# Item 0's attention rows: loads moved to SyncE behind batch 3, split behind the sixth normalisation, 22 identity products at the start

### Which function is being tuned?

```python
xn = _layernorm(x)                                  # (8, 512, 256)
q, k, v = xn @ Wq + bq, xn @ Wk + bk, xn @ Wv + bv  # 16 heads of 16
qc = xn @ Wcq + bcq
kc, vc = ctx @ Wck + bck, ctx @ Wcv + bcv           # ctx (8, 1601, 128)
y = softmax(causal(q k^T / 4)) v + softmax(qc kc^T / 4) vc
x = x + tanh(g_xattn) * (y @ Wp + bp)
x = x + tanh(g_ffn) * ffn(_layernorm(x))            # 2 layers, top 2 of 6 experts, shared part
```

### Which lines change?

SyncE's loop over the batches is cut after three of them; there it issues the zero rows and item 0's 18 loads of rows, which ScalarE issued before during the sixth and seventh batch. GpSimd makes the `pow` of batches 4 and 5, waits until the sixth batch (number 5) is normalised, splits item 0's keys and queries, and makes the last two `pow` after that. TensorE makes 22 products of the 128x128 identity with itself, into a bank that batch 0 overwrites, before the first transposes.

```diff
--- before.py
+++ after.py
@@ -335,7 +335,13 @@
                                  ).then_inc(s_wr["v"], 16)
 
                 load_x(1)
-                with sp.Fori(0, B - 2) as b:
+                with sp.Fori(0, 3) as b:
+                    body(b, True, True)
+                first.load_zeros(sp)
+                for r in range(3):
+                    for h in range(2):
+                        first.load_rows(sp, h, r, QS, KS)
+                with sp.Fori(3, B - 2) as b:
                     body(b, True, True)
                 body(B - 2, True, False)
                 body(B - 1, False, False)
@@ -357,13 +363,15 @@
                 pool.wait_ge(s_xn, QT * 4 + 1)
                 first.clear(pool)
                 const.masks(pool)
-                for n in range(4, B):
+                for n in range(4, 6):
                     power(n)
-                pool.wait_ge(s_xn, QT * B + 1)
+                pool.wait_ge(s_xn, QT * 6 + 1)
                 pool.wait_ge(first.s_ld, 16 * 6)
                 first.split_keys(pool, first.K, 0)
                 pool.wait_ge(first.s_qld, 16 * 14)
                 first.split_queries(pool, first.Q, 0)
+                for n in range(6, B):
+                    power(n)
 
             @block.vector
             def _(dve):
@@ -478,17 +486,13 @@
                     act.wait_ge(s_out, NO * n + 1)
                     act.activation(ctxH[:, :], ctxr[:, :], ACT.Copy).then_inc(s_ctxH, 1)
 
-                def body(b, more, early=None):
+                def body(b, more):
                     seen = set()
                     for k, o in enumerate(outs):
                         if k == NSELF and more:
                             x_high(b + 1)
                         if k not in rank:
                             continue
-                        if early == 0 and rank[k] == 0:
-                            first.load_zeros(act)
-                        if early is not None and rank[k] in (0, 3, 6):
-                            first.load_rows(act, early, rank[k] // 3, QS, KS)
                         tile, cg, c0, n, bias = parts(o)
                         if o[3] not in seen:
                             act.wait_ge(s_wr[o[3]], 16 * b + 1)
@@ -504,10 +508,8 @@
                     weight_high(n)
                 ctx_high(0)
                 act.wait_ge(s_bias, 16 * 3 + 1)
-                with act.Fori(0, B - 3) as b:
+                with act.Fori(0, B - 1) as b:
                     body(b, True)
-                body(B - 3, True, 0)
-                body(B - 2, True, 1)
                 body(B - 1, False)
                 first.load_values(act, VS)
                 const.gates(act)
@@ -568,6 +570,10 @@
                                           cH[:, 1, :], cL[:, 1, :], True, True)
                         ins.then_inc(s_out, 1)
 
+
+                pe.wait_ge(const.s_m, 2)
+                for _ in range(22):
+                    pe.matmul(acc[NBANK - 1][:, 0:P], idf[:, :], idf[:, :], start=True, stop=True)
                 transpose_x(0)
                 with pe.Fori(0, B - 1) as b:
                     body(b, True)
```

### Where does the old version spend its time?

One profiled execution on the slowest core, in us unless ns is written; L12 is line 12 of the kernel. 1 busy time (PEld: TensorE's weight loads), 2 busy tenths in 40 slices (PEclk: granted clock), 3 DMA queues, 4 the chain that ended last, 5 costly groups with the idle time before them and its releaser, 6 DMA issues. The chain is left out here.

```text
span 2442.5 us, 55819 instructions
## 1 busy us (share of the span) xinstructions
PE 2330.3 (95%) x20454; PEld 1492.8 (61%) x20454; DVE 1847.0 (76%) x3107; ACT 1556.0 (64%) x3328; POOL 1079.7 (44%) x663
## 2 busy tenths in 40 slices
PE   7997999999999999999999999899999989999996
PEld 7984444444444444444444444587887868878785
DVE  6768999999999999999999997385434644544647
ACT  3431888888888888888888888653344424433442
POOL 0225756564647464646565651124224152332514
PEclk9996999999999999999999999888999999999998
DMA  7898565545454545454545430552344223312623
GB/s 249 327 317 158 100 103 78 92 75 90 76 91 76 88 79 88 82 86 84 86 84 84 86 60 13 181 185 76 104 131 133 81 73 107 100 65 87 190 80 109
DMA packets 172466, 272.01 MB, mean 111 GB/s; under 512 B 48276, under 2 KB 115064, under 8 KB 170808
## 3 DMA queue, kind: packets, MB, share of 16 engines
q1 hardware_dynamic: 158856, 231.81, 42.1%
q0 software_dynamic: 12288, 33.57, 4.5%
q10 hardware_dynamic: 1072, 3.23, 0.6%
HBM read 165.20 MB, written 101.98 MB: 109 GB/s over the span
## 5 line engine op out<-in xcount | busy, mean ns | idle before, releaser
L867 ACT ACTIVATE at_P<-at_ST 128x512 f32<-128x512 f32 (+4 forms) x2176 | 1091.4, 558 | 235.3 <-PE at_ST L910 189.5
L820 DVE TENSOR_REDUCE f_part<-at_R 128x2 f32<-128x804 f32 x1024 | 953.4, 990 | 45.9 <-PE at_R L898 27.7
L925 PE MATMUL at_OP<-at_P,at_V 128*32 128x256 f32 x8192 | 622.7, 384 | 3.5 <-ACT at_O L875 0.8
L910 PE MATMUL at_ST<-at_Q,at_K 64*128 64x512 f32 (+4 forms) x1428 | 324.7, 428 | 1.0 <-ACT at_P L867 0.9
L925 PEld LDWEIGHTS at_OP<-at_P,at_V 128*32 128x32 f32 x8192 | 173.1, 108 | 249.0 <-ACT at_P L867 183.0
L808 POOL TENSOR_SCALAR_AFFINE_SELECT at_P<-at_P 128x512 f32<-128x512 f32 x128 | 81.2, 634 | 497.2 <-ACT at_P L867 497.2
L898 PE MATMUL at_R<-at_K,at_Q 64*128 64x402 f32 x1344 | 272.6, 401 | 2.0 <-POOL at_Q L116 2.0
L910 PEld LDWEIGHTS at_ST<-at_Q,at_K 64*128 64x128 f32 (+1 forms) x1428 | 155.2, 181 | 127.1 <-ACT at_P L867 113.6
L817 DVE TENSOR_REDUCE f_mx<-at_R 128x2 f32<-128x256 f32 (+3 forms) x256 | 204.5, 820 | 34.8 <-PE at_R L891 29.0
L1056 POOL DMA_INDIRECT sorted<-c_XR,c_IDX x128 | 127.8, 998 | 231.4 <-DVE c_bcmp L1132 88.8
L1906 DVE TENSOR_TENSOR ex_ab<-ex_bank,ex_sg 128x256 f32<-128x256 f32 x148 | 62.7, 424 | 219.9 <-ACT ex_sg L1989 188.7
(11 more groups left out here) (252 smaller groups left out, 4543.8 us busy)
## 6 DMA issues: line engine op xcount, KB each, us to landing
f_kraw<-k_rows SPq DMA_DIRECT2D x372, 88.0 KB, 5.3
f_qraw<-q_rows SPq DMA_DIRECT2D x372, 64.0 KB, 2.8
expert_rows<-ex_rb SPq DMA_DIRECT2D x148, 128.0 KB
ex_xb<-sorted SPq DMA_DIRECT2D x72, 256.0 KB
v_items<-pj_vbuf SPq DMA_DIRECT2D x8, 2176.0 KB, 8.0
f_kraw<-k_rows SPq DMA_DIRECT2D x186, 88.1 KB, 5.7
k_rows<-pj_kpart SPq DMA_DIRECT2D x16, 800.5 KB, 4.2
sorted<-f_zero SPq DMA_DIRECT2D x74, 128.0 KB, 3.9
```

The source lines that it names most:

```text
L820: dve.tensor_reduce(part[:, :, p, q, c], buf[:, :, 0:XC], AX.X, ALU.max).then_inc(s_drain, 1)
L867: act.activation(Pt[(NKT * n + s) % NP][0:rows, h, c0:T], ST[(NST * n + s * G + h) % NB][0:rows, c0:T], ACT.Exp, scale=SCALE).then_inc(s_e ...
L910: pe.matmul(ST[t % NB][0:rows, c0:T], K[n % NU][half, p, keys], Q[n % NU][half, kind, p, c0:T], start=True, stop=True).then_inc(s_st, 1)
L925: ins = pe.matmul(OP[32 * h:32 * h + 2 * D, at], V[n % 2][0:rows, key_tile(s), h, :], Pt[(NKT * n + s) % NP][0:rows, h, at], start=s in (0 ...
```

### What were the times without the change?

| what | us |
|---|---|
| timed executions, median (lowest to highest) | 2442.22 (2440.08 to 2448.39) |
| the profiled execution's own time / its span | 2444.21 / 2442.5 |
| PE busy / DVE / ACT / POOL in the span | 2330.3 / 1847.0 / 1556.0 / 1079.7 |
| first products of the transposes / of batch 0 start at | 11.08 / 14.54 |
| `pow` of the 6th, 7th, 8th batch starts at | 106.48, 127.47, 150.10 |
| `v_items` write of batch 4 (counted from 0) is issued at | 122.09 |
| ScalarE's queue issues item 0's rows between | 121.6 and 159.2 |
| keys of item 0 split from / to | 169.23 / 183.92 |
| last product of `stage_project` ends at | 190.5 |

### Faster or slower?

The kernel needs nearly the same time, 0.41% more.

| | before | after |
|---|---|---|
| timed executions, median of 20 each, us | 2441.6 | 2451.89 |
| lowest, us | 2434.75 | 2442.82 |
| ratio, 95% interval | | 1.0041 (1.0029 to 1.0053) |
| the profiled execution's own time / its span, us | 2444.21 / 2442.5 | 2447.48 / 2445.7 |

The interval is 7 to 13 us above before. The profiled execution of after is 4.4 us faster than the median of its kernel, so its span shows too little of the loss; the stages inside it have to be compared. One execution of before took 2684.23 us and is left out of the ratio.

The account below looks back on a forecast made before the run. TensorE was taken to pace the kernel up to the change of stages, DMA engines close behind. 3.5 + 1.7 + 0.3 = 5.5 us off 2442.2 gave 2436.7 us, between 2431.5 and 2442.0.

Parts of the forecast that it names:

- fewer stalls around the row loads: Batches 5 and 6: loads cost about 6 us there; 2 to 3 us return at about 80 us, so 3.5 us won.
- the identity products at the start: Batch 0: an earlier clock rise wins 1.5 us in its products and perhaps 0.5 in the transposes; together 1.7.
- the split: Change of stages: long done before item 0, but item 1 waits 1.97 us for its own split; counted as 0.3 us.
- 2 to 3 us of stalls return: At about 80 us, DMA share 0.9: SyncE's own writes and the x load queue behind 20 issues, costing 2 to 3 us.
- the share of the DMA engines that was free: Batches left after about 80 us: DMA share is 0.9, so the engines have some room in each for the moved loads.
- a slower end: 20 issues hold SyncE, x and batch 3's q writes land late; 14 us lost against 6 won, 2450 us; chance 0.05.
- the late `pow`: In the slower case, VectorE stalls in batch 4 and the late `pow` stalls the transposes of batch 6.
- the `pow` of the seventh batch: The split takes 20 us of GpSimd between two `pow` 21.0 us apart; the seventh may come 2 us late, mostly absorbed.
- The gain at item 0's start: Split ended at 190.7 before, item 0 began at 192.2; having it long done is worth at most 1.6 us.

### Why was the prediction wrong?

I forecast 2436.7 us and no change, 5.5 us less than before: 3.5 from fewer stalls around the row loads, 1.7 from the identity products at the start, 0.3 from the split. The kernel took 2451.89 us against 2441.6.

**The failed step: "2 to 3 us of stalls return" where the loads go.** 17.8 us returned, while the 7.2 us of before (I had read 6) went. The main cause of the loss is that item 0's 20 row issues were put in one lump on SyncE's queue, which also carries every transfer that the batches wait for. With the loads at the new, early time, but on ScalarE's queue and in the six portions of before, batches 3 to 7 took 110.87 us against 111.20 before; with the lump on SyncE they took 121.76. So in this stretch loads that merely come earlier cost nothing. That comparison carries both the queue and the lump (and the products and the place of the split, which are accounted for below).

**Undoing one half gives little back, since the other half is enough.** At the early time, portions on SyncE's queue took 120.15 us, 9.3 over 110.87, and the lump on ScalarE's queue 118.65, 7.8 over, in part because ScalarE then issued for 17 us and evicted nothing; both together took 121.76, 10.9 over. (These kernels have the products and an earlier split too.) Moving only the context load out from behind the lump, which removed the longest single wait of 16.5 us, gave back 1.9 (119.84): the writes that free `kpart` and `qpart` stood behind the same lump and made waits of 16.7 and 11.3 us. In batches 5 and 6, moving only the queue cost 3.6 us (114.80), 4 us of the whole.

**The mechanism that I had in hand and priced too low.** I wrote that SyncE's writes and the x load now queue behind 20 issues, and still counted the cost by the share of the DMA engines that was free. I even named the way in which it would end: 20 issues that hold SyncE, late q writes, 14 us lost against 6 won, 2450 us. I gave a slower end a chance of 0.05. Its number was nearly right and its first half too (17.8 lost against 7.2); the x load and the late `pow` that I put beside it were not what the batches of after stood for. The free share is a measure of work, and the work was the same: from 80 to 200 us the share summed over six windows of 20 us was 5.5 with the early portions on ScalarE and 5.4 in after. What differs is who is served first. From 104 to 108 us the engines are full at 124 GB/s in after and full at 348 in before. Behind the rows in the same queue the context landed 16.4 us after its issue, against 7.7, and afterwards, from 140 us on, the engines had a share of 0.77 to 0.82 again, room that the batches could not use, since TensorE needs 21 us for a batch in any case.

**What a late transfer costs can be read from one write.** A batch's evictions of `v` need the last batch's `v_items` write to have landed. In all eight traces the loss of a batch (what it takes beyond 20.98 us, the last one beyond 20.07) follows that landing, counted from the write's issue; undisturbed it is 7.8 us:

| landed after, us | batch too long by, us |
|---|---|
| 6.9 to 8.8 | 0 (0.4, 1.8 and 2.3 where the early split was in the way) |
| 12.2 to 12.7 | 0.8 to 1.2 |
| 13.5 to 13.7 | 1.6 to 1.7 |
| 14.9 to 15.6 | 4.0 to 5.2 |
| 16.3, 16.4 | 5.8, 5.9 |
| 18.3, 18.3, 20.0 | 7.7, 8.6, 8.1 |

The batches with the lump's own issues (batch 3 of three kernels, 7.5 to 10.2 us too long) are not in it, as they waited for other transfers or for ScalarE. So a delay of 4 to 5 us costs about 1 us here, and beyond it each further microsecond costs about one or somewhat more. The portions of before kept every landing to 15.3 us; on SyncE's queue at the early time two took 18.3.

The Trainium skill (DMA: Bandwidth & Descriptors, Queues, rings and completion order) says that each DMA engine takes turns, packet by packet, between the queues that have work for it. By that rule rows on a queue of their own let a batch's transfers through, and rows in the same queue do not. The landings of 16.3 and 15.1 us with the queue moved, against 15.3 and 12.2 before, go that way, but the later times of issue could make the same difference, and no run here isolates the rule. The same page (Issuing engines are not separate DMA queues) says that issuing from several engines saves issue time only; for throughput no run here speaks against it. For the time that a waiting batch loses, the early portions differed: writes landed after 12.7 to 15.0 us with ScalarE issuing and two after 18.3 with SyncE.

**The early split was not free either.** GpSimd splits item 0's rows between two of its `pow`, and I had put the risk on the `pow` of the seventh batch, which might come 2 us late. That `pow` waited for VectorE, 4.57 us after the split was done, so nothing was lost there. But VectorE's low part of the context took 4.92 us instead of 1.83, because it came while GpSimd was in the query split (135.40 to 140.02 us); timeline of VectorE after:

```profile
136.79 4.92 DVE L412 TENSOR_TENSOR pj_ctxL<-pj_ctxr,pj_ctxH 128x1602 fp32r<-128x1602 f32 x1 [0.85 <-ACT pj_ctxH L487]
```

That batch took 22.75 us, 1.8 over the undisturbed. In the kernel before the same split stretched the same instruction to 3.55 us at 171.18, in a batch 1.0 us too long. But that batch also had a write landing after 12.2 us, and one with 12.7 us and no split was 0.8 too long. So the early split is 1 to 2 us of the difference, not its cause.

**The gain at item 0's start did not exist.** I allowed 0.3 us, at most 1.6, for a split that no longer ends just ahead of item 0's first product. It was out of the way by 60 us, and the 1.6 us ahead of item 0's first product stayed: they belong to TensorE's own change of stage. Item 1 waited 2.39 us for its split, and came 8.9 us later than before, with SyncE's last write.

**The start was right where it came.** I counted 1.7 us for the identity products, which were to bring TensorE's higher clock forward; in the profiled execution the first `v_items` write came 2.1 us earlier. But the gain is not in every execution: see below.

**The sum by stages:** 10.6 us of stalls more, 2.1 less at the start, 8.5 in all; measured 7 to 13.

**Not settled:** why portions on SyncE cost 9.3 us over 110.87 in batches 3 and 4, but 3.6 over 111.20 in batches 5 and 6. By the landings it is two writes at 18.3 us against 16.3 and 15.1. What made these later is open: the first of the two kernels also had an earlier split and the products, and behind its portions all loads of x and context were still to come, while the last of the portions in batches 5 and 6 have no x load behind them. No run separates these. Nor was it tried to give `vbuf` a second buffer.

### What carries over to other kernels?

In this kernel a bulk load with time to spare belonged neither in the queue of the transfers that the batches wait for, nor in one lump on an engine that has evictions to make. Of the kernels tried, another queue with six portions was best; how small a portion must be was not tested. The measure for it is the consumer's slack: here a write could land 4 to 5 us later than the usual 7.8 us with a loss of only about 1 us for the batch. Count such a move by when each transfer beside or behind it is needed, not by the free share of the DMA engines. And when one wait in a trace is 16 us long, look at what else stands behind the same obstacle before expecting that removing it gives 16 us back: here it gave 1.9.

### What did the runs show of the hardware?

**The same 22 products raised the clock in time in some executions only.** The first `v_items` write came at 36.06 us in two of the five traces with the products, at 37.66 in one, and at 38.85 and 38.81 in two, where the three traces without have 38.20, 38.07 and 38.14. In the kernel with one context load moved ahead of the lump the clock was high for the transposes and low again for batch 0's products:

```profile
2.68 6.82 PE L580 MATMUL pj_acc<-c_idf 128*128 128x128 f32 x44 [2.68 <-POOL c_idf L140]
11.03 1.09 PE L530 MATMUL pj_tps<-c_idf,pj_xn 128*128 128x128 f32 x8 [1.53 <-DVE pj_xn L406]
13.85 0.79 PE L98 MATMUL pj_acc<-pj_xH,pj_wL 128*128 128x512 f32 x1 [1.72 <-DVE pj_xL L412]
14.43 0.63 PE L99 MATMUL pj_acc<-pj_xL,pj_wH 128*128 128x512 f32 x1
```

There the products ended at 9.50 us, in the trace with the gain at 10.41; the engine stood 1.53 us instead of 0.65 ahead of the transposes, and the products that follow took 0.63 us until 19.5 us. That is the 1.2 GHz level against 2.4. It fits the ratio of 0.9995 of the kernel with the products alone, which is less than a steady gain of 2.4 us would give, though its interval allows it.

**A VectorE instruction with two inputs in SBUF waits for GpSimd's to end.** The context's low part takes 1.83 us alone. In after it ended at 136.79 + 4.92 = 141.71, 1.69 us behind GpSimd's end at 140.02; with the lump on ScalarE it took 5.50 us and ended 1.69 us behind GpSimd's end at 139.68. The other way round, GpSimd's key split of before, at 173.15, took 10.77 us instead of 9.23 while VectorE's 3.55 us ran to 174.73. With one input in PSUM there was no such wait: in after VectorE's evictions of `v` at 125.61 took their usual 1.42 us while GpSimd's key split ran from 123.99 to 133.22. The Trainium skill (SBUF — State Buffer, SBUF: two separate sides) calls the interface that both share an exclusive lock, held for a whole instruction by the one that came first; the numbers agree.
